# A two-layer transformer kernel: one of the last stage's products of weights, and the norm and turn of the second attention's first rows, moved into the end of the expert stage

## The diff under test

The product W_Q by V_fwd is made in the expert stage: its two matrices are loaded ahead of expert 3's weights, into two new fp32 buffers, split behind the last expert, multiplied by TensorE behind the keys and values, and evacuated by ScalarE and VectorE into a buffer that the last stage keeps. The norm, the split and the turn of the second attention's first four tiles stand in the expert stage too, ahead of its barrier. The last stage has 9 products in place of 10 and loads 10 matrices in place of 12; at the end of the second attention one matrix is split in place of two. A few buffers of the first attention and the shared MLP take shared homes.

```diff
 class Homes:
+        self.a, self.b = (sb(n, [P, 2, KT, BLK], F16) for n in ("a", "b"))
...
 # experts()
+        map32 = [sb(f"map{i}", [P, KT, D], F32) for i in range(2)]
+        map16 = [A.homes.a, w1[E % 2]]
...
 # experts(), TensorE
-            for n in range(2, len(heads) + 2 * BATCH):
+            for n in range(2, TURNS + TPB):
                 if n >= len(banks):
-                    e.wait_ge(A.s["k_out"], n - len(banks) + 1)
+                    e.wait_ge(*bank(n - len(banks))[1])
+                out = bank(n)[0]
                 if n < len(heads):
-                    A.tensor_keys(*heads[n], banks[n % len(banks)])
+                    A.tensor_keys(*heads[n], out)
+                elif n < FACTORS:
+                    A.tensor_values((n - len(heads)) // 2, n % 2, out)
+                elif n < TURNS:
+                    m = n - FACTORS
+                    e.wait_ge(A.s["w_lo"], 3)
+                    split3(nc, out, lambda h, k: map16[0][:, h, k, m * P:(m + 1) * P], lambda h, k: map16[1][:, h, k, :],
+                           range(KT)).then_inc(s["c_mm"], 1)
                 else:
-                    A.tensor_values((n - len(heads)) // 2, n % 2, banks[n % len(banks)])
+                    A.nrm.tensor_turn(n - TURNS, out)
...
 # experts(), ScalarE, behind scalar_query() in the last expert
+                    for i in range(2):
+                        e.wait_ge(s["ids_in"], 48)
+                        e.activation(map16[i][:, 0, :, :], map32[i][:, :, :], ACT.Copy, scale=WS).then_inc(A.s["w_hi"], 1)
...
 # experts(), ScalarE, at the end
+            def factors(m):
+                e.wait_ge(s["c_mm"], m + 1)
+                e.activation(A.homes.b[:, 0, m, :], bank(FACTORS + m)[0], ACT.Copy, scale=1.0 / WS).then_inc(s["c_hi"], 1)
+
+            A.nrm.scalar_deviation(0)
+            for t in range(0, TPB, 2):
+                factors(t)
+                A.nrm.scalar_high(t)
+                A.nrm.scalar_high(t + 1)
+                factors(t + 1)
+            for t in range(0, TPB, 2):
+                A.nrm.scalar_turned(t, bank(TURNS + t)[0])
...
 # experts(), VectorE, at the end
+            A.nrm.vector_stats(0)
+            A.nrm.vector_rstd(0)
+            for t in range(0, TPB, 2):
+                A.nrm.vector_z(t)
+                A.nrm.vector_z(t + 1)
+                factors(t)
+                A.nrm.vector_low(t)
+                A.nrm.vector_low(t + 1)
+                factors(t + 1)
+            for t in range(1, TPB, 2):
+                A.nrm.vector_turned(t, bank(TURNS + t)[0])
...
 # experts(), SyncE
             X.sync_second(2)
             sync_clear(nc, before.s)
+            for i, n in enumerate(("W_Q", "V_fwd")):
+                e.dma_start(map32[i][:, :, :], I["L1_ffn_" + n].rearrange("(k p) m -> p k m", p=P)
+                            ).then_inc(s["ids_in"], 16)
             for x in range(3, E):
                 fetch(x)
...
 # second attention, end
-        for i, m in enumerate((1, 1, 2, 3) if maps_ahead else ()):
-            at(UNITS + m, "maps", i // 2, i % 2)
+        for i, m in enumerate((1, 2) if maps_ahead else ()):
+            at(UNITS + m, "maps", 0, i)
...
 # last stage
-    MAPS = ("W_Q", "router_w1T", "W_invT", "W_K", "V_fwd", "W_OT", "W_fwd", "W_inv_exp", "V_inv", "U_fwd", "U_inv", "bT")
+    MAPS = ("router_w1T", "W_invT", "W_K", "W_fwd", "W_OT", "W_inv_exp", "V_inv", "U_fwd", "U_inv", "bT")
...
-        products = ((wq, f0, into(router[0]), 2, 0), (inv, wq, into(inv_q), 3, 0), (inv, wk, into(inv_k), 4, 0),
-                    (inv_q, f0, into(router[1]), 4, 2), (wq, f1, into(left[0]), 5, 0), (wk, f0, into(right[0]), 7, 0),
-                    (inv_q, f1, into(left[1]), 8, 0), (inv_k, f0, into(right[1]), 9, 3), (f1, wo, up0, 10, 0),
-                    (f0, wo, up1, 11, 0))
+        products = ((wq, f0, into(router[0]), 1, 0), (inv, wq, into(inv_q), 2, 0), (inv, wk, into(inv_k), 3, 0),
+                    (inv_q, f0, into(router[1]), 3, 2), (wk, f1, into(right[0]), 4, 0), (inv_q, f0, into(left[1]), 6, 0),
+                    (inv_k, f1, into(right[1]), 7, 3), (f0, wo, up0, 8, 0), (f1, wo, up1, 9, 0))
```

More of the change, by code:

```diff
@@ L253, with __init__ @@
 class Attention:
-    def __init__(self, nc, ctx, I, layer, ring, s, src, homes, wv=None):
+    def __init__(self, nc, ctx, K, I, layer, ring, s, src, homes, wv=None):
         self.nc, self.I, self.layer, self.s, self.src = nc, I, layer, s, src
@@ L268, in __init__ @@
             self.ctxb = [self.x[g][:, :, 0:CTX + P] for g in (3, 4)]
+            self.nrm = Norm(nc, ctx, "at1", s, K, self.x, homes)
+            self.nrm.tiles = [s[f"tile{t}"] for t in range(1, TPB)]
             self.mine = sb("mine", [P, HG])
@@ L394, in attention @@
               [maps_ahead.gen[:, :, :].rearrange("p b (k n) -> p (b k) n", n=256), ps("S", [P, HG, 256])[:, :, :]])
-        nrm = Norm(nc, ctx, tag, s, K, A.x, A.homes)
-        if not L0:
-            nrm.tiles = [s[f"tile{t}"] for t in range(1, TPB)]
+        nrm = Norm(nc, ctx, tag, s, K, A.x, A.homes) if L0 else A.nrm
         wq, wk, wv = A.wq, A.wk, A.wv
@@ L412, in attention @@
             rs = [sb(f"rs{i}", [P, HH], F32) for i in range(3)]
-            wo = sb("wo", [P, 2, KT, D], F16)
-            oT = sb("oT", [P, 2, KT, BLK], F16)
+            wo, oT = A.homes.b, A.homes.a
             bq, bqs, bk = sb("bq", [P, KT], F32), sb("bqs", [P, KT], F32), sb("bk", [P, KT], F32)
@@ L438, in attention @@
             if b == 0:
[L439 to L444, removed]
-                if L0:
+                if L0:
+                    for i in range(2):
+                        at(-1, "stats", 0, i)
+                    for t in range(0, TPB, 2):
+                        for what in ("prepare", "low"):
+                            at(-1, what, 0, t)
+                            at(-1, what, 0, t + 1)
                     at(-1, "split", 0, 0)
                     at(-1, "keys", 0, 0)
-                for t in range(TPB):
-                    at(-1, "turn", 0, t)
-                if L0:
+                    for t in range(TPB):
+                        at(-1, "turn", 0, t)
                     at(-1, "biases", 0, 0)
@@ L682, in piece @@
                 elif what == "maps":
-                    maps_ahead.scalar_split(B, k, maps_ahead.early[B])
+                    maps_ahead.scalar_split(B, k, maps_ahead.early[1])
                 elif what == "split_ahead":
@@ L729, in scalar @@
             if maps_ahead:
-                e.wait_ge(maps_ahead.s["w_hi"], 4)
+                e.wait_ge(maps_ahead.s["w_hi"], 2)
             if rows_ahead:
@@ L800, in piece @@
                 elif what == "maps":
-                    maps_ahead.vector_split(B, k, maps_ahead.early[B])
+                    maps_ahead.vector_split(B, k, maps_ahead.early[1])
                 elif what == "split_ahead":
@@ L890, in vector @@
             if maps_ahead:
-                e.wait_ge(maps_ahead.s["w_lo"], 4)
+                e.wait_ge(maps_ahead.s["w_lo"], 2)
             if rows_ahead:
@@ L1083, in shared_and_route @@
         nrm, homes = H.nrm, H.homes
-        nrm.zT.append(sb("zT1", [P, 2, KT, BLK], F16))
-        wgu = [homes.w, sb("wgu1", [P, 2, KT, 512], F16), homes.q16, sb("wgu3", [P, 2, KT, 512], F16)]
+        nrm.zT.append(homes.a)
+        wgu = [homes.w, homes.b, homes.q16, sb("wgu3", [P, 2, KT, 512], F16)]
         wdn = sb("wdn", [P, 2, FB, D], F16)
@@ L1483 @@
 EX_SEMS = ("ids_in ids_mm idx w1_in0 w1_in1 w1_in2 w2_in0 w2_in1 w2_in2 w1_hi w1_lo w2_hi w2_lo"
-           " x_mm x_act x_vec up_mm silu a ahi alo dn_mm o_out")
+           " x_mm x_act x_vec up_mm silu a ahi alo dn_mm o_out c_mm c_hi c_lo")
 class Experts:
@@ L1601, in experts, with bank @@
         banks = [b[:, :] for b in tr] + [b[:, j, :] for b in gu for j in range(2)]
+        map32 = [sb(f"map{i}", [P, KT, D], F32) for i in range(2)]
+        map16 = [A.homes.a, w1[E % 2]]
         heads = [(g, m) for g in range(BATCH) for m in range(KT)]
         halves = lambda bank: bank[:, :].bitcast(F16).rearrange("p (h k n) -> p h k n", h=2, k=KT)
+        def bank(n):
+            if n < len(heads):
+                left = A.s["k_out"], n + 1
+            elif n < len(heads) + 2 * BATCH:
+                left = A.s["v_out"], n - len(heads) + 1
+            else:
+                left = s["c_lo"], n - len(heads) - 2 * BATCH + 1
+            return banks[n % len(banks)], left
+        FACTORS = len(heads) + 2 * BATCH
+        TURNS = FACTORS + KT
         def tensor():
@@ L1652, in tensor @@
                            lambda h, k: w2[x % 3][:, h, k, :], range(EK)).then_inc(s["dn_mm"], 1)
-            for n in range(2, len(heads) + 2 * BATCH):
+            for n in range(2, TURNS + TPB):
                 if n >= len(banks):
-                    e.wait_ge(A.s["k_out"], n - len(banks) + 1)
+                    e.wait_ge(*bank(n - len(banks))[1])
+                out = bank(n)[0]
                 if n < len(heads):
```

(103 more changed lines are left out.)

## The program it belongs to

```python
x = x + tanh(g_xattn[0]) * L0_xattn(layernorm(x), ctx, mask)   # 16 heads, 154 keys, biases, output map
x = x + tanh(g_ffn[0])   * L0_ffn(layernorm(x))                # shared MLP + 64 experts, top 8, capacity 256
x = x + tanh(g_xattn[1]) * L1_xattn(layernorm(x), ctx)         # Q = q @ wq.T, K, V; softmax; no output map
x = x + tanh(g_ffn[1])   * L1_ffn(layernorm(x))

def L1_ffn(x):                                                 # "fused experts", the last stage
    Q, K = x @ W_Q.T, x @ W_K.T
    fwd = branch(Q, K, V_fwd, W_fwd, U_fwd, b_fwd)
    inv = branch(Q @ W_inv.T, K @ W_inv.T, W_inv_exp, V_inv, U_inv, b_inv)
    return (fwd + alpha * inv) @ W_O.T

def branch(Q, K, V, W, U, b):                                  # 8 factors of rank 64
    prod = einsum('btd,kdr->btkr', Q, V) * cumsum(einsum('btd,kdr->btkr', K, W), axis=1)
    w = softmax(gelu(Q @ router_w1.T + router_b1) @ router_w2.T + router_b2 + expert_bias)
    out = einsum('btkr,kdr->btd', prod * w[..., None], U) + w @ b
    return out / arange(1, T + 1)[None, :, None]
```

## Where the time went without the edit

| what | value |
| --- | --- |
| median of 3 runs | 2884.95 us |
| profiled execution | 2881.79 us, span 2880.1 us |
| TensorE (matmul) busy | 2710.1 us (94%) |
| VectorE, ScalarE, GpSimd busy | 1641.1, 1526.7, 1039.2 us |
| granted TensorE clock, mean | 0.984 |
| DMA, whole span | 277.75 MB, mean 96 GB/s |

### Its profile

How to read it: one execution, slowest core, us unless ns; L and a number is a source line. 1 busy time by engine, 2 the same in 40 slices (tenths; PEclk the granted TensorE clock), 3 DMA queues, 4 the chain that set the end, 5 groups by cost and what they waited for, 6 DMA issues and landing times. The chain is left out here.

```text
span 2880.1 us, 47274 instructions
## 1 busy us (share of the span) xinstructions
PE 2710.1 (94%) x18014; PEld 1531.7 (53%) x18014; DVE 1641.1 (57%) x2727; ACT 1526.7 (53%) x3658; POOL 1039.2 (36%) x823
## 2 busy tenths in 40 slices
PE   6988988999999989999999889999999999999999
PEld 4554544444444457777777545555444444444444
DVE  7788885755555356566566468788643422343232
ACT  5888885323333146666666479999443222332221
POOL 2444452365455646666666401011102111220111
PEclk9999999999999999999999989999999999999999
DMA  4011103211111269999999700101410000000000
GB/s 154 20 54 49 49 16 138 72 45 45 52 49 34 74 202 280 291 291 290 280 283 287 202 26 31 60 31 47 159 48 1 30 30 15 15 30 30 15 1 30
DMA packets 152320, 277.75 MB, mean 96 GB/s; under 512 B 20000, under 2 KB 28960, under 8 KB 152096
## 3 DMA queue, kind: packets, MB, share of 16 engines
q1 hardware_dynamic: 115232, 207.39, 20.4%
q0 software_dynamic: 36864, 67.34, 11.2%
HBM read 198.86 MB, written 75.89 MB: 95 GB/s over the span
## 5 line engine op out<-in xcount | busy, mean ns | idle before, releaser
L1426 POOL DMA_INDIRECT ids<-sh_tk,sh_su x256 | 269.7, 1053 | 254.3 <-PE sh_gu L53 83.9
L53 PE MATMUL ex_gu<-ex_xT,ex_h 128*128 128x256 f16 x3072 | 345.8, 273 | 3.5 <-issue 2.6
L53 PEld LDWEIGHTS ex_gu<-ex_xT,ex_h 128*128 128x128 f16 x3072 | 300.4, 98 | 51.7 <-issue 2.9
L1762 POOL DMA_INDIRECT xp<-ex_oo,ex_to x128 | 240.2, 1877 | 176.0 <-ACT ex_oo L1703 138.6
L2339 POOL TENSOR_TENSOR fe_prodT<-fe_pp,fe_prodT 128x512 f16<-128x512 f32 x64 | 76.7, 1199 | 604.5 <-ACT fe_prodT L2103 604.5
L533 PE MATMUL at_g<-id,at_p 128*128 128x128 f32 x1280 | 211.2, 289 | 45.1 <-POOL at_p L930 23.7
L1557 DVE SCALAR_TENSOR_TENSOR ex_h<-ring,ex_h 128x1024 f16<-128x1024 f32 x128 | 151.1, 1222 | 149.4 <-ACT ex_h L1547 149.4
L533 PEld LDWEIGHTS at_g<-id,at_p 128*128 128x128 f32 x1280 | 165.3, 170 | 116.3 <-issue 48.3
L701 ACT ACTIVATE at_s<-at_s,at_mx 128x154 f32<-128x154 f32 x512 | 210.5, 417 | 0.1
L929 POOL TENSOR_TENSOR at_p<-at_s,at_rs 128x1024 f32<-128x1024 f32 x64 | 121.5, 1898 | 242.3 <-DVE at_rs L828 242.3
L53 PE MATMUL at_g<-hm_zT,hm_w 128*128 128x512 f16 x768 | 186.8, 396 | 12.5 <-ACT hm_zT L187 12.0
(11 more groups left out here) (328 smaller groups left out, 5696.6 us busy)
## 6 DMA issues: line engine op xcount, KB each, us to landing
ring<-L_ffn_expert_gate_up_w SPq DMA_DIRECT2D x64, 1024.0 KB
ring<-L_ffn_expert_down_w SPq DMA_DIRECT2D x64, 512.0 KB
ring<-x SPq DMA_DIRECT2D x24, 1024.0 KB, 5.7
x<-ring SPq DMA_DIRECT2D x16, 1024.0 KB, 5.4
zrows<-hm_zs SPq DMA_DIRECT2D x32, 256.0 KB
xp<-ring SPq DMA_DIRECT2D x8, 1024.0 KB
out<-ring SPq DMA_DIRECT2D x8, 1024.0 KB, 4.3
ring<-xp SPq DMA_DIRECT2D x7, 1024.0 KB, 7.5
```

What stands on the lines that cost most here:

```text
L53: mm = nc.tensor.matmul(out, lhs(a, k), rhs(b, k), start=start and i == 0 and j == 0, stop=stop and i == n - 1 and j == 2)
L1426: e.indirect_dma_start(ids, bass.IndirectOffsetOnAxis(slotu[b % 2][:, t, j:j + 1], 0), pair[b % 2][:, t, j, :], None, bounds_check=SLOTS - ...
L1762: e.indirect_dma_start(dst, bass.IndirectOffsetOnAxis(to[:, n:n + 1], 0), o32[y % 2][:, t, :], None, bounds_check=T + SLOTS - 1, oob_is_er ...
```

## Measured

Change in run time: -0.37%.

The changed kernel takes 2872.06 us (median of 5 runs, 2870.26 to 2874.99) against 2884.95 us beside it (2882.35 to 2886.62): ratio 0.9963, 95% interval 0.9951 to 0.9975, that is 7 to 14 us faster. The profiled execution took 2870.3 us in its span, that of before 2880.1 us. Run again for the experiments, the same kernel stood at 0.9967 (0.9950 to 0.9984); one of its 12 runs there took 3527 us and one of 35 of the kernel before 3534 us, both at a granted clock of 0.749, and the ratios leave them out.

A forecast was written before the change was run, and what follows sets the result against it. The prediction took TensorE to bound the last stage and DMA transfers to hold back the expert stage. It summed 2884.95 - 10.5 - 1 + 4.5 to about 2878 us, with a range from 2872 to 2884 us.

The forecast's parts named there:

- 10.5 us, the busy time of one such product: Last stage: TensorE is never idle there, so the product that leaves takes its whole length, 48 matmuls, 10.5 us.
- the product ran in that wait for nothing: Boundary before the second attention: the product runs from 1646.0 to about 1656.5 us, while TensorE has nothing to do.
- the forecast's draw: Boundary: later turns and faster projections cancel, so the second attention starts its scores at about the same time.
- a later last turned tile: Boundary: VectorE does norm, split and low halves in one row, finishing near 1660.7 us, some 2.5 us later.
- faster projections: Second attention's first projections: TensorE no longer rests, so 24 matmuls go from 7.63 us towards about 5.3 us.
- The end of the second attention: Before the last stage: one split less; TensorE's 0.95 us barrier wait may go, say 1 us gained.
- the price of the loads: Expert stage: transfers hold it back; loading 2.1 MB at 290 GB/s takes 7.2 us, 4.5 us counted.

## Afterwards

### Why the prediction was right, and which term was off

The forecast was 2878 us, 7 us faster, with a range of 2872 to 2884; the time came out 12.9 us lower by medians and 10.7 us by the ratio, at the lower edge of the range. That it lies inside is a narrow thing, the median being 0.06 us above the bound: the forecast had most of the mechanism, but priced the loads some 3 us too high and left out 1.5 us of gain at the boundary, and both errors point the same way.

**Main cause: 10.4 us of matmuls left a stage that TensorE bounds.** The last stage, from its barrier to the end, took 847.15 and 847.00 us in two profiles before and 836.66 to 836.78 us in six profiles of the changed kernel and its variants. TensorE's busy time in that stage fell by as much, from 829.6 to 819.2 us, so what it doesn't work stayed at 17.6 and 17.5 us. The forecast had 10.5 us, the busy time of one such product. This step was right.

**The product costs nothing where it went.** TensorE had stood idle there from the end of the values until the first split tile of the new rows. In the forecast the product ran in that wait for nothing. With the product cut to four small matmuls in its new place, all else left, the kernel stood at 0.9964 of the time before, with it at 0.9967: 0.9 us, inside the intervals. In that run TensorE waited 10.40 us for the first tile. This step was right.

**The boundary came out 1.5 us better than the forecast's draw.** The forecast let a later last turned tile (2.5 us, VectorE having more to do there) cancel with faster projections, the first 24 matmuls of the second attention (7.63 us down to 5.34 us at the full clock). The second part is as measured; the first was mis-sized: from the issue of the load of the first rows the projections start after 15.2 to 15.5 us where they had started after 14.6 us, 0.6 to 0.9 us of delay. From that load to the first scores it is 21.4 to 21.6 us where it was 22.9 to 23.0 us. The end of the second attention gives another 1.3 us (from its last store but three to TensorE's first matmul of the last stage, 2032.95 - 1889.76 = 143.2 us before, 2033.64 - 1891.75 = 141.9 us after), for which the forecast had 1 us. Of it, 0.6 us is TensorE's wait for the barrier there, 0.95 us before and 0.35 us in all six profiles with one matrix less to split.

**The step that failed is the price of the loads.** The product's two matrices, 2.1 MB, are now loaded at the start of the expert stage. The forecast read a DMA share of 1.01 at 290 GB/s, with TensorE busy 96% of the time, as transfers that hold the stage back, and charged 4.5 of the 7.2 us that 2.1 MB take at that rate. Without the loads the kernel stood at 0.9968 of the time before, with them at 0.9967, and the expert loop took 592.1 us against 592.6. The intervals of the two ratios leave 6 us either way, so this just excludes the full 7.2 us, and it supports no cost, but doesn't exclude one of a few us. The share was no ceiling: behind the start of the stage, in the same 40 us, the engines moved 281 GB/s at a share of 0.99 without the loads and 327 GB/s at 1.05 with them, 1.8 of the 2.1 MB on top of everything else. The Trainium skill ("Perfetto Trace Analysis", Identifying the Most-Contended Engine) says to judge the DMA by HBM utilization and not by occupancy, as its 16 engines make occupancy misleading; the runs agree, since the rate rose by a sixth from a share of 0.99.

The idea behind the charge was not empty, only mis-sized. Three further loads of 2.1 MB in the middle of the stage, behind the weights of experts 15, 30 and 45, made the kernel 0.40% slower than the changed one, about 4 us each on the mean, though the third of them cost nothing in its stretch. The loop took 12.8 us more: TensorE was idle 7.5 us more, 4.3 us of it in longer waits for gathered rows (20.0 to 24.3 us), and busy 5.3 us more for the same matmuls, as its granted clock fell more often. How much of this follows from the loads and how much is scatter isn't separated. Why the first load, at the start, costs less than these is not shown. In the stretch in which it moves TensorE hardly waits, with 39.39 to 40.00 of 40 us busy in the profiles with it, while around the first load in the middle it is busy 36.12 of 40 us; this suggests a store of rows and weights already fetched, but no run varied it. What the first load costs is known to a few us only: the loop of the kernel before took 585.1 and 591.1 us in two profiles of the same kernel, and without the loads 592.1 us, mean 589.4; with one load 593.0, 592.6, 591.3 and 587.2 us, mean 591.0. The difference of 1.6 us lies within that scatter, a part of which is again the granted clock: TensorE's busy time for the same matmuls of the loop is 562.5 and 564.4 us before, 567.3 us without the loads, and 563.9 to 566.5 us with one load.

Summed again with measured terms: 10.4 + 1.5 + 1.3 - 1.6 = 11.6 us faster, where the ratio says 7 to 14 us. Only the first term is known to a tenth of a us; the last one could be nothing.

**The norm had to move along.** With the product left in its new place but the norm, split and turn of the first rows put back behind the barrier, the kernel stood at 0.9983 of the time before: some 5 us of the gain go, though the interval (0.9972 to 0.9994) overlaps that of the changed kernel (0.9950 to 0.9984). The trace is clearer: from the end of the values to the first scores it is 28.6 us in place of 20.0 and 20.7 us, because the barrier then waits for the product and VectorE and ScalarE start only behind it. Expected were 8 to 10 us. That holds when the rows' load is issued at the end of the values or before; it was issued 2.6 us behind it there, and counted from the load the price is 4.7 us, as part of the product ran in the load's own time.

### What to carry to other kernels

Independent matmuls moved from a stage that TensorE bounds into a wait for data paid their whole length here, and about 1 us more, as TensorE's clock stayed up for the first work behind the wait. That extra isn't sure: behind another wait of 7.25 us the clock was back before the projections began. The work of the other engines for which TensorE waits has to be let past the barrier too, or 5 to 9 us of some 11 are lost. Don't price an extra transfer by the DMA share: read whether GB/s rises elsewhere at the same share, and whether data arrives late for anybody in the very stretch where the transfer will move. And before a difference of a few us between two stages is explained, profile the unchanged kernel a second time.

### What the runs showed that was not expected

- The DMA share stood at 0.97 to 1.07 at anything from 264 to 351 GB/s in stretches of 40 us of the same stage, over all profiles; it doesn't tell how much more can be moved.
- With 10.5 us of matmuls more, the way from the load of the first rows to the first scores was 1 us shorter (21.5 against 22.54 us), since the 24 matmuls behind them took 5.34 us in place of 6.79 us.
- One kernel's expert loop of about 590 us varied by 6 us between two executions, while the last stage of 847 us, with few transfers (31 GB/s on the mean), repeated within 0.15 us.
- The same 4852 or 4853 matmuls of the expert loop kept TensorE busy for 562.5 to 571.4 us, by how often its granted clock fell: never in the shortest case, and for the equal of 8.6 us in the longest. One such fall followed waits of only 1.73 and 0.45 us.
